# Gated feed-forward layer: the rounding to the high part goes to ScalarE, one chunk behind, and the low part goes behind the next gating on VectorE

## The diff under test

In the gated layer alone, ScalarE makes the high part: a new function `gated_high` is an ACTIVATE with Identity from `f_raw` into `f_ha[0]`. It waits for the chunk's gating, and stands in ScalarE's order behind the silu of the next chunk. VectorE no longer makes the high part there. It does the gating of chunk `o`, and then the low part of chunk `o - 1` (`gated_low`), which waits for the new semaphore `f_hi`; behind the last gating both remaining low parts follow. The other layers are as before.

```diff
+        f_hi = sem("f_hi")
...
+        def gated_high(act, i, o):
+            after(act, f_up_taken, i, KH, o + 1)
+            nc.scalar.activation(f_ha[0][:, o, :], f_raw[:, o % 3, :], ACT.Identity).then_inc(f_hi, 1)
+
         def ffn_scalar(act):
             for i in range(B):
                 for m in range(F_HID):
                     o = m % KH
                     n = 2 * o if m < KH else m + KH
+                    if m == KH:
+                        gated_high(act, i, KH - 1)
                     after(act, f_mm_full, i, F_MM, n + 1)
                     after(act, f_split, i, F_HID, max(m - 2, 0))
                     nc.scalar.activation(f_raw[:, m % 3, :], ps[:, ring_bank(n), :],
                                          ACT.Silu if m < KH else ACT.Gelu,
                                          scale=col(("w1_s", "h1_s", "h2_s")[m // KH], o)).then_inc(f_act_out, 1)
+                    if 0 < m < KH:
+                        gated_high(act, i, m - 1)
...
-                order = Order(dve, f_dve, i, F_HID + 3 * TT)
+                order = Order(dve, f_dve, i, F_HID - KH + 3 * TT)
+
+                def gated_low(o):
+                    dve.wait_ge(f_hi, i * KH + o + 1)
+                    nc.vector.tensor_tensor(f_ha[1][:, o, :], f_raw[:, o % 3, :], f_ha[0][:, o, :].bitcast(F32),
+                                            ALU.subtract).then_inc(f_split, 1)
+
...
-                        after(dve, f_up_taken, i, KH, o + 1)
+                        if o:
+                            gated_low(o - 1)
+                        if o == KH - 1:
+                            gated_low(o)
                     else:
                         after(dve, f_act_out, i, F_HID, m + 1)
-                    hi, lo = (part[:, o, :] for part in (f_hb if m // KH == 1 else f_ha))
-                    order.step(nc.vector.tensor_copy(hi, raw))
-                    nc.vector.tensor_tensor(lo, raw, hi.bitcast(F32), ALU.subtract).then_inc(f_split, 1)
+                        hi, lo = (part[:, o, :] for part in (f_hb if m // KH == 1 else f_ha))
+                        order.step(nc.vector.tensor_copy(hi, raw))
+                        nc.vector.tensor_tensor(lo, raw, hi.bitcast(F32), ALU.subtract).then_inc(f_split, 1)
```

## The program it belongs to

```python
def _tlin(x, w, s):
    return jnp.einsum('bsi,oi->bso', x, w) * s
h = jax.nn.silu(_tlin(x, w1_w, w1_s)) * _tlin(x, w2_w, w2_s)
h = jax.nn.gelu(_tlin(h, h1_w, h1_s), approximate=False)
h = jax.nn.gelu(_tlin(h, h2_w, h2_s), approximate=False)
return _tlin(h, w3_w, w3_s)
```

## Baseline

| | us |
|---|---|
| median of 3 runs | 806.73 |
| lowest and highest | 806.55, 811.68 |
| the profiled execution's own time | 811.0 |
| its span, first to last instruction | 809.1 |
| TensorE matmuls busy | 749.0 (93% of the span) |
| VectorE busy | 459.4 (57%) |
| ScalarE busy | 247.8 (31%) |
| GpSimd busy | 182.1 (23%) |

### One profiled run, no edit

One profiled execution on the slowest core, in us unless ns is written; L12 is line 12 of the kernel. 1 busy time (PEld: TensorE's weight loads), 2 busy tenths in 40 slices (PEclk: granted clock), 3 DMA queues, 4 the chain that ended last, 5 costly groups with the idle time before them and its releaser, 6 DMA issues.

```text
span 809.1 us, 11322 instructions
## 1 busy us (share of the span) xinstructions
PE 749.0 (93%) x4178; PEld 580.0 (72%) x4178; DVE 459.4 (57%) x894; ACT 247.8 (31%) x455; POOL 182.1 (23%) x183
## 2 busy tenths in 40 slices
PE   5999899999899999999999999998888699999995
PEld 3766576678677878887888778775555598677674
DVE  3546479888972593249433943278798752333331
ACT  1615133142321132122222221236566332223221
POOL 2012235552100020002000200046565211222221
PEclk9979999999999999999999999998999899999998
DMA  9970800003100000000000000009112779799850
GB/s 325 380 243 2 362 2 1 0 1 130 80 2 2 2 2 2 2 2 2 2 3 2 2 2 2 2 15 368 48 49 83 254 273 317 260 283 300 306 165 7
DMA packets 21726, 86.64 MB, mean 107 GB/s; under 512 B 3229, under 2 KB 12384, under 8 KB 16352
## 3 DMA queue, kind: packets, MB, share of 16 engines
q1 hardware_dynamic: 19088, 78.18, 27.3%
q0 software_dynamic: 2560, 7.34, 2.8%
HBM read 79.22 MB, written 18.35 MB: 121 GB/s over the span
## 4 chain that ended last, share of the span: by engine, by line
PE 71%; DVE 18%; issue 6%; ACT 2%; DMA 2%; POOL 1%; SPq 0%; DVEq 0%; POOLq 0%; ACTq 0%
PE ps L1172 30%; PE ps L2170 8%; PE ps L2143 6%; PE ps L591 5%; PE ps L542 4%; PE ps L2135 3%; DVE f_ha_hi L1272 2%; DVE f_raw L1266 2%; PE ps L1324 2%; PE ps L528 2%; DVE head_max L1780 1%; PE ps L620 1%; DVE head_sum L1789 1%; PE ps L1536 1%; DMA xs<-rows,token_in 1%
## 5 line engine op out<-in xcount | busy, mean ns | idle before, releaser
L1249 ACT ACTIVATE f_raw<-ps,cols 128x512 f32<-128x512 f32 x96 | 66.2, 690 | 250.4 <-PE ps L1172 220.4
L1172 PE MATMUL ps<-f_hb_hi,fh 128*128 128x512 f32 x256 | 101.2, 395 | 2.5 <-DVE inexact L376 2.5
L1172 PE MATMUL ps<-f_ha_hi,fh 128*128 128x512 f32 x256 | 100.0, 391 | 3.2 <-ACT f_raw L1249 3.2
L1172 PE MATMUL ps<-f_hb_lo,fh 128*128 128x512 f32 x256 | 100.4, 392 | 0.0
L1172 PE MATMUL ps<-f_ha_lo,fh 128*128 128x512 f32 x256 | 99.6, 389 | 0.0
L1272 DVE CAST f_ha_hi<-f_raw 128x512 fp32r<-128x512 f32 x64 | 32.8, 512 | 89.3 <-ACT f_raw L1249 88.2
L2170 PE MATMUL ps<-ew,hT 128*128 (+1 forms) x320 | 72.8, 381 | 2.8 <-ACT hT L2223 1.8
L2170 PEld LDWEIGHTS ps<-ew,hT 128*128 128x128 f32 (+1 forms) x320 | 52.5, 169 | 17.2 <-issue 5.0
L1076 POOL TENSOR_TENSOR rstd_all<-var_eps,const 128x4 f32<-128x4 f32 x4 | 4.1, 1036 | 244.8 <-DVE var_eps L337 244.8
L1172 PEld LDWEIGHTS ps<-f_ha_hi,fh 128*128 128x128 f32 x256 | 48.1, 188 | 14.8 <-DVE f_ha_lo L1273 4.9
L1172 PEld LDWEIGHTS ps<-f_hb_hi,fh 128*128 128x128 f32 x256 | 48.7, 190 | 12.9 <-DVE f_hb_lo L1273 2.6
(11 more groups left out here) (320 smaller groups left out, 1355.9 us busy)
## 6 DMA issues: line engine op xcount, KB each, us to landing
ew<-in_ew SPq DMA_DIRECT2D x27, 1028.0 KB, 7.5
fh<-fh_copy SPq DMA_DIRECT2D x2, 4096.0 KB, 14.3
ew<-in_ew SPq DMA_DIRECT2D x1, 8192.0 KB, 22.5
b_rows<-in_eb SPq DMA_DIRECT2D x14, 256.0 KB, 4.3
fw<-fw_copy SPq DMA_DIRECT2D x3, 1024.0 KB, 7.1
x_res<-in_x SPq DMA_DIRECT2D x4, 512.0 KB, 11.0
rows<-x_res SPq DMA_DIRECT2D x4, 512.0 KB, 3.6
rows<-xn_e SPq DMA_DIRECT2D x4, 512.0 KB, 3.1
```

The lines of the kernel that those rows point to most:

```text
L1172: ins = nc.tensor.matmul(out, *((xk, wk) if swap else (wk, xk)), start=(k == 0 and part == 0), stop=(k == w.shape[1] - 1 and part == 1))
L1249: nc.scalar.activation(f_raw[:, m % 3, :], ps[:, ring_bank(n), :], ACT.Silu if m < KH else ACT.Gelu, scale=col(("w1_s", "h1_s", "h2_s")[m ...
```

## On the chip

Change in run time: -1.2%.

The changed kernel takes 798.75 us in the median of six runs (797.95 to 804.85), where 797.8 was predicted. The kernel before, beside it, takes 810.37 (806.55 to 811.74, six runs too; the three shown first had the median 806.73). The ratio is 0.9884 with a 95% interval of 0.9843 to 0.9924: 9.4 us less, 6 to 13 by the interval (the medians lie 11.6 us apart). A second set of runs on another occasion gave 0.9893 (0.9862 to 0.9924); one execution of the kernel before in that set took 1541.97 us, in a slow state, and is left out of the ratio.

A forecast was written before the change was run, and what follows sets the result against it. VectorE, late with the gatings, was taken to hold up TensorE in the gated layer; four turns' waits of 2.94, 2.05, 1.98 and 1.98 us, 8.95 in all, off 806.73 gave 797.8 us, range 795.0 to 803.0.

The forecast's parts named there:

- nine waits in the gated layer: TensorE's pauses for gating or silu: one inside the layer and one at its end per turn, one extra in turn 0.
- the sum: Gated layer, four turns: TensorE's pauses given back, 2.94, 2.05, 1.98 and 1.98 us, 8.95 us in all.
- the first rival: Gated layer: inner pauses go, the one at its end returns at about 1 us each turn; 801.8 us, chance 0.17.
- the collisions: VectorE in the gated layer slowed beside GpSimd's two passes; without them it would be some 3 us earlier each turn.
- step-by-step walk: Gated layer: VectorE's timings traced with 0.1 us per hand-over, leaving 1.9 us slack in turn 1, none in turn 0.
- check of weights: Feed-forward, turn 0: TensorE waits 2.51 us for it behind chunk 15; claimed to keep its length and move whole.
- the second rival: Turn 0: TensorE arrives 2.9 us sooner but waits that much longer for the check of weights; 800.7 us, chance 0.08.
- slower rival: Gated layer: ScalarE reloads its table at every switch between silu and Identity, 1.283 us each; 848 us, chance 0.04.
- turning point: Gated layer: the length of ScalarE's rounding beyond which the kernel was to get slower, 1.85 - 0.69 = 1.16 us.
- the formula: Loss in the gated layers: 4 turns x 5 chunks x ScalarE's time per chunk beyond 1.85 us; 41 us with table reloads.

The follow-up runs named there:

- three roundings: The changed kernel with each gated chunk rounded three times on ScalarE, each behind a wait for the one before; 808.4 us in one execution.
- order alone: The kernel before with the gating one chunk ahead, high and low parts both staying on VectorE; 801.85 us, ratio 0.9902.
- move alone: The changed kernel with the rounding on ScalarE directly behind its own chunk's silu, the low part directly behind its own gating; 806.72 us, ratio 0.9963.
- two roundings: The changed kernel with each gated chunk rounded twice on ScalarE, the second behind a wait for the first; 799.54 us in one execution.

## Afterwards

### Why the prediction was right

*What bounds.* The nine waits in the gated layer went, and with them 9.00 us of windows against 8.95 in the sum; none came back at the start of `fh1`, so the first rival fell. Holding back GpSimd's passes shows the cause that the prediction read from the rows: the collisions.

*The number.* 798.75 us against 797.8 is a closer hit than the working earned. The forecast started from 806.73, the median of three executions; six give 810.37, and the same 8.95 us off that is 801.4. The medians then fell by 11.6 us, 2.2 more than the stretch accounts for. The gain in the stretch, 9.39 against 8.95, is the fair test. Whether the gain lies beyond 1%, to which the prediction gave 0.85, the ratio does not settle: its interval goes from 0.8% to 1.6%.

*What fh1 adds.* The sum had no term for the slow matmuls behind a wait; 0.39 us of the 9.39 came from there. The prediction had them at the low end of its range only.

*The step-by-step walk.* Rounding: 0.63 us taken, 0.628 measured. In turn 1 the walk had gating 5 end 9.4 us behind the start of gating 0 (295.7 - 286.33); measured are 9.15 (293.22 - 284.07), and 2.1 us of slack where it had 1.9. In turn 0 the walk had none, and let up to 0.3 us stay; gating 5 ended at 208.82, 0.79 us ahead of `fh1` (209.61), and 2.97 us went where 2.94 were to be had.

*The collisions.* That the low part takes the copy's place in them was right, as was the rule of the Trainium skill ("SBUF — State Buffer", "Who interferes with whom") set beside it: 1.87 and 1.72 us for low parts 1 and 2, and 0.74 for the gating between them, in the midst of GpSimd's passes.

*The check of weights.* Its wait kept its length (2.51 and 2.56 us) and moved as a whole, so the second rival fell.

*The slower rival.* It didn't come: eight table loads, no more. But its terms were partly wrong. It added up the lengths of ScalarE's rows, 0.69 us for the silu and the rounding on top, and put the turning point at a rounding of 1.16 us. With 1.3 us of rounding nothing is lost: the rows overlap, and a chunk takes 1.76 us, less than the 1.85 that the point stands for. With three roundings a chunk takes 2.43, 0.58 over the 1.85, and the formula gives 4 x 5 x 0.58 = 12 us, where some 13 were measured. That is partly luck, since only 3.2 us of them lie in the gated layers, where the rival put the loss. Where between 1.76 and 2.43 us a chunk the loss begins, no run shows.

*Which half does it.* The prediction counted on both, and did not say what each is worth. In the stretch: order alone 5.44 us, move alone 2.38, both 9.39. Together they give more than the sum of 7.8: the order hides the hand-over that the move adds, and the move lets VectorE catch up in turn 0, where the window with the order alone still loses 1.9 us. The order is the larger half by itself, and holding back GpSimd's passes, without either, gives 8.92.

### What to carry to other kernels

When an engine is late, look first at the few instructions that take three or four times their usual length: here two per turn, each beside another engine's pass, and holding the passes back by one wait gave nearly the whole gain of a rewrite. Moving work to an idle engine adds hand-overs; it pays when the receiving engine runs a chunk behind, so that something stands in front of each of them. And put an instruction that depends on nothing between two that depend on each other: the same three instructions took 1.72 us in place of 1.85.

### What the hardware showed beyond that

Executions of one kernel differ by some 7 us (797.95 to 804.85), and hardly any of it lies in the feed-forward stretch, 325.01 and 325.04 us in the two profiles of the changed kernel. Part of it goes with TensorE's granted clock early on. From 12 to 60 us it was 0.89 of full in the first profile of the changed kernel and 0.96 in the second, and the first gated matmul came at 194.90 and 191.01 us. With the three roundings, whose code up to there is the same, it was 1.00, and that matmul came at 190.40:

```profile
12.00:60.00 48.00, 46.20 (x216) 33.42 (x216) 25.54 (x54) 16.59 (x33) 8.55 (x11) 0.89 0.96 332
```

```profile
12.00:60.00 48.00, 46.21 (x240) 32.89 (x238) 28.67 (x59) 20.70 (x40) 10.05 (x12) 1.00 0.96 331
```

The clock is not all of it. With two roundings it was 1.00 as well, and that matmul came at 192.04, later than at 0.96. What follows the stretch took between 279.8 us (three roundings) and 283.1 (the first profile of the changed kernel); what makes that difference, the 2.60 us named with the result among it, stays open.

The clock also differs behind the wait for the check. In the changed kernel, after 2.56 us without a matmul, the granted clock was 0.63 of full over the next 3.55 us, mostly at its lower level, 1.2 in place of 2.4 GHz; with two roundings, after 2.51 us without one, it stayed at 1.00, and `fh2` of turn 0 took 29.93 us in place of 31.58:

```profile
241.45:245.00 3.55, 3.55 (x10) 2.83 (x11) 0.00 (x0) 0.00 (x0) 0.00 (x0) 0.63 0.00 0
```

```profile
238.78:242.30 3.52, 3.52 (x15) 2.91 (x16) 0.00 (x0) 0.00 (x0) 0.00 (x0) 1.00 0.00 0
```

Of the nine profiles with this wait, the two with added roundings have 1.00 behind it, and the seven others 0.52 to 0.63. Whether that goes with the kernel or with the execution stays open. A difference of two or three us between kernels is therefore read better from the stretch that was changed than from whole times.
